# The order of VectorE's work in the embedding loop of a transformer tower, and where the extremes of the normalised rows are taken

## The diff under test

VectorE's program in the embedding loop becomes three pieces: `summed` (additions, statistics, variances), `normalised` and `extremes`. `summed(0)` runs first; then each turn of the loop runs `normalised(b)`, `summed(b + 1)` and `extremes(b)`, and the last batch's `normalised` and `extremes` stand behind the loop. Inside `summed`, the operations of neighbouring pairs of tiles alternate, and each waits for the one instruction whose result it reads (`until`). `xn` has eight buffers. `extremes` reduces one batch of `xnT` into `xext`, and the next block reduces `xext`.

```diff
--- before.py
+++ after.py
@@ -51,6 +51,11 @@
         if seen is not None:
             self.eng.sem_inc(seen, 1)
 
+    def until(self, n, seen=None):
+        self.eng.wait_ge(self.sem, self.base * self.per + n if self.per else self.base + n)
+        if seen is not None:
+            self.eng.sem_inc(seen, 1)
+
     def go(self, ins):
 
         self.n += 1
@@ -128,6 +133,7 @@
         stX = ExitStack()
         sbX, _, _ = alloc(stX)
         xnT = sbX("xnT", [CH, 2, T], F32)
+        xext = sbX("xext", [CH, 2, 2, B], F32)
         with ExitStack() as st:
             sb0, ps0, sem0 = alloc(st)
             posb = sb0("posb", [P, TPB, C], F32)
@@ -151,7 +157,7 @@
             mv = sb0("mv", [P, TPB, 2], F32)
             std = sb0("std", [P, TPB], F32)
             rstd = sb0("rstd", [P, TPB], F32)
-            xn = sb0("xn", [P, 2, C], F32)
+            xn = sb0("xn", [P, TPB, C], F32)
             tps = [ps0(f"tps{k}", [CH, 2, 256]) for k in range(2)]
             gps = [ps0(f"gps{k}", [P, 2, C]) for k in range(4)]
             s_ld = sem0("e_loaded")
@@ -233,43 +239,82 @@
                     for q in range(4):
                         w = slice(q * T // 4, (q + 1) * T // 4)
                         v.tensor_scalar(srow[:, w], srow[:, w], sel[:, 0:1], None, ALU.is_equal).then_inc(s_oh, 1)
-                    PER = 2 * HB + 2 * TPB + 2
                     first = ch.n
-                    with v.Fori(0, B) as b:
-                        ch = Chain(v, s_ch, b * PER + first)
-                        for u in range(HB):
+                    ADD, PER = 2 * HB + 2 * TPB + 1, 2 * HB + 2 * TPB + 4
+
+                    def summed(b, ch, seen):
+                        done = {}
+
+                        def e(u):
+                            v.wait_ge(s_seg, b * HB + u + 1)
+                            if u >= 2:
+                                ch.until(done["h", u - 2], seen)
+                            ch.go(v.tensor_tensor(e1[:, u % 2, :, :], gps[u][:, :, :], posb[:, 2 * u:2 * u + 2, :], ALU.add))
+                            done["e", u] = ch.n
+
+                        def h(u):
                             p = 2 * (u % (EB // 2))
-                            step = b * HB + u
-                            v.wait_ge(s_seg, step + 1)
                             v.wait_ge(s_gath[u % (EB // 2)], b * 32 + 32)
-                            ch.link(v.tensor_tensor(e1[:, u % 2, :, :], gps[u][:, :, :], posb[:, 2 * u:2 * u + 2, :], ALU.add))
-                            ins = v.tensor_tensor(h0[:, ds(b * TPB + 2 * u, 2), :], e1[:, u % 2, :, :],
-                                                  tokb[:, p:p + 2, :], ALU.add)
-                            ch.link(ins)
+                            ch.until(done["e", u], seen)
+                            ch.go(v.tensor_tensor(h0[:, ds(b * TPB + 2 * u, 2), :], e1[:, u % 2, :, :], tokb[:, p:p + 2, :],
+                                                  ALU.add))
+                            done["h", u] = ch.n
+
+                        def stats(u):
+                            ch.until(done["h", u], seen)
                             v.sem_inc(s_used, 1)
                             for t in (2 * u, 2 * u + 1):
                                 ch.go(v.bn_stats(bst[:, t, :], h0[:, ds(b * TPB + t, 1), :].rearrange("p a c -> p (a c)")))
-                        ch.join()
-                        v.sem_inc(s_seen, 1)
+                        e(0)
+                        e(1)
+                        for u in range(HB):
+                            h(u)
+                            if u + 2 < HB:
+                                e(u + 2)
+                            if u:
+                                stats(u - 1)
+                        stats(HB - 1)
+                        ch.join(seen)
                         for u in range(TPB):
                             ch.go(v.bn_aggr(mv[:, u, :], bst[:, u, :]))
-                        ch.join()
-                        ch.link(v.tensor_scalar(mv[:, :, 1], mv[:, :, 1], EPS, None, ALU.add))
+                        ch.join(seen)
+                        ch.link(v.tensor_scalar(mv[:, :, 1], mv[:, :, 1], EPS, None, ALU.add), seen)
                         v.sem_inc(s_var, 1)
+
+                    def normalised(b, ch, seen):
                         v.wait_ge(s_std, b + 1)
-                        ch.link(v.reciprocal(rstd[:, :], std[:, :]))
+                        ch.link(v.reciprocal(rstd[:, :], std[:, :]), seen)
                         for u in range(TPB):
-                            p = u % 2
 
                             v.wait_ge(s_tr, b * TPB + u + 1)
-                            v.tensor_scalar(xn[:, p:p + 1, :], h0[:, ds(b * TPB + u, 1), :], mv[:, u, 0:1],
+                            v.tensor_scalar(xn[:, u:u + 1, :], h0[:, ds(b * TPB + u, 1), :], mv[:, u, 0:1],
                                             rstd[:, u:u + 1], ALU.subtract, ALU.mult).then_inc(s_xn, 1)
+
+                    def extremes(b, ch):
+                        v.wait_ge(s_ev, b * TPB + TPB + 2)
+                        v.sem_inc(s_seen, 1)
+                        rows = xnT[:, :, ds(b * N, N)]
+                        ch.go(v.tensor_reduce(xext[:, 0, :, ds(b, 1)].rearrange("p c a -> p (c a)"), rows, axis=AX.X,
+                                              op=ALU.max))
+                        ch.go(v.tensor_reduce(xext[:, 1, :, ds(b, 1)].rearrange("p c a -> p (c a)"), rows, axis=AX.X,
+                                              op=ALU.min, negate=True))
+                    summed(0, ch, None)
+                    assert ch.n == first + ADD, (ch.n, first + ADD)
+                    with v.Fori(0, B - 1) as b:
+                        ch = Chain(v, s_ch, b * PER + first + ADD)
+                        normalised(b, ch, s_seen)
+                        summed(b + 1, ch, s_seen)
+                        extremes(b, ch)
                     assert ch.n == PER, (ch.n, PER)
+                    ch = Chain(v, s_ch, (B - 1) * PER + first + ADD)
+                    normalised(B - 1, ch, None)
+                    extremes(B - 1, ch)
+                    ch.join()
 
                 @block.tensor
                 def _(pe):
                     pe.wait_ge(s_const, 3)
-                    pe.sem_inc(s_tr, 2)
+                    pe.sem_inc(s_tr, TPB)
 
                     def segments(b, u):
                         step = b * HB + u
@@ -286,8 +331,8 @@
                         p = u % 2
                         pe.wait_ge(s_xn, b * TPB + u + 1)
                         pe.wait_ge(s_ev, b * TPB + u + 1)
-                        pe.transpose(tps[p][:, 0, 0:P], xn[:, p, 0:CH], ident[:, :])
-                        pe.transpose(tps[p][:, 1, 0:P], xn[:, p, CH:C], ident[:, :]).then_inc(s_tr, 1)
+                        pe.transpose(tps[p][:, 0, 0:P], xn[:, u, 0:CH], ident[:, :])
+                        pe.transpose(tps[p][:, 1, 0:P], xn[:, u, CH:C], ident[:, :]).then_inc(s_tr, 1)
 
                     for u in range(HB):
                         segments(0, u)
@@ -306,7 +351,7 @@
                         act.activation(std[:, :], mv[:, :, 1], ACT.Sqrt).then_inc(s_std, 1)
                         for u in range(TPB):
                             p = u % 2
-                            act.wait_ge(s_tr, b * TPB + u + 3)
+                            act.wait_ge(s_tr, b * TPB + u + TPB + 1)
                             act.activation(xnT[:, :, ds((b * TPB + u) * P, P)], tps[p][:, :, 0:P],
                                            ACT.Copy).then_inc(s_ev, 1)
 
@@ -355,8 +400,8 @@
                 def _(v):
                     ch = Chain(v, s_ch)
                     ch.link(v.memset(g2[:, :], -3e38))
-                    ch.link(v.tensor_reduce(cst[:, :, 0], xnT[:, :, :], axis=AX.X, op=ALU.max))
-                    ch.link(v.tensor_reduce(cst[:, :, 1], xnT[:, :, :], axis=AX.X, op=ALU.min, negate=True))
+                    ch.link(v.tensor_reduce(cst[:, :, 0], xext[:, 0, :, :], axis=AX.X, op=ALU.max))
+                    ch.link(v.tensor_reduce(cst[:, :, 1], xext[:, 1, :, :], axis=AX.X, op=ALU.max))
                     ch.link(v.tensor_tensor(cst[:, :, 2], cst[:, :, 0], cst[:, :, 1], ALU.max))
                     v.wait_ge(s_ld, 16)
                     ch.link(v.tensor_reduce(cst[:, :, 3], ws[:, :, :], axis=AX.X, op=ALU.max, apply_absolute_value=True))
```

## The program it belongs to

```python
h = segm_table[seg] + pos[None] + token_table[tok]        # (8, 1024, 192)
x = (h - mean(h, -1)) / sqrt(var(h, -1) + 1e-5)
gmax = maximum(abs(x).max(axis=(0, 1)), 1e-8)             # per channel
wmax = maximum(abs(qkv_w).max(axis=0), 1e-8)
cs = 2.0 ** round_ln(gmax ** 0.35 / wmax ** 0.65)
xq = fq_act(x / cs)        # needs the least and the greatest x / cs
...                        # qkv product, attention, projection, experts
```

## Baseline

| what | before |
|---|---|
| time, median of 3 | 5246.68 us (5245.25 to 5248.32) |
| profiled execution: its own time, and its span | 5249.61 us, 5248.0 us |
| VectorE busy, whole kernel | 4499.4 us (86%) |
| TensorE busy, whole kernel | 4142.0 us (79%) |
| VectorE busy from 34 to 122 us (88 us of the embedding loop) | 65.06 us |
| TensorE busy in the same stretch | 38.79 us |
| ScalarE busy in the same stretch | 28.45 us |
| VectorE busy from 139.0 to 173.5 us | 34.43 us |
| granted TensorE clock in these stretches | 1.00 |
| granted TensorE clock, mean over the span | 0.603 |

### Profiler output for the unedited kernel

The page is one execution under the profiler, slowest core; times in us unless marked ns, Lnnn a source line. Parts: engine busy times, 40 slices in busy tenths (PEclk is TensorE's granted clock), DMA queues, the critical chain, the costliest instruction groups (busy, mean ns, idle before and its releaser), DMA issues. The chain is left out here.

```text
span 5248.0 us, 71905 instructions
## 1 busy us (share of the span) xinstructions
PE 4142.0 (79%) x17358; PEld 1690.6 (32%) x17359; DVE 4499.4 (86%) x8828; ACT 3516.5 (67%) x3611; POOL 793.9 (15%) x853
## 2 busy tenths in 40 slices
PE   3376778787688888888888888888888725899999
PEld 1122111111122222222222222222222225776678
DVE  6853999999999999999999999999999985435555
ACT  2155444444399999999999999999999932111111
POOL 5000222222100000000000000000000020630045
PEclk9975555555555555555555555555555555899999
DMA  3012000000023333333333333333333306212233
GB/s 56 6 29 46 7 7 7 7 7 7 6 66 77 75 79 75 76 80 75 77 78 76 79 76 76 79 76 76 79 76 76 81 10 182 83 61 77 77 98 99
DMA packets 914557, 324.98 MB, mean 62 GB/s; under 512 B 829109, under 2 KB 900959, under 8 KB 914207
## 3 DMA queue, kind: packets, MB, share of 16 engines
q1 hardware_dynamic: 893000, 283.40, 22.7%
q0 software_dynamic: 21504, 40.93, 2.9%
HBM read 61.52 MB, written 61.36 MB: 23 GB/s over the span
## 5 line engine op out<-in xcount | busy, mean ns | idle before, releaser
L974 PE MATMUL rem<-lev,ident 128*128 128x512 f16 x1536 | 952.2, 620 | 443.3 <-ACT sq L1022 442.6
L1078 DVE SCALAR_TENSOR_TENSOR ex<-sq,sc,pw 128x1024 f32<-128x1024 f32 x768 | 982.4, 1279 | 40.8 <-ACT sq L1022 21.2
L975 PE MATMUL rem<-halv,mident 128*128 128x512 f16 x1536 | 973.4, 634 | 0.0
L1040 ACT ACTIVATE ex<-ex,esum 128x1024 f32<-128x1024 f32 x768 | 876.8, 1142 | 0.0
L1022 ACT ACTIVATE sq<-rem,sc 128x1024 f32<-128x1024 f32 x768 | 847.6, 1104 | 8.1 <-PE rem L975 8.1
L1054 ACT ACTIVATE rat<-ex 128x2048 uint16<-128x2048 f32 x384 | 733.7, 1911 | 19.6
L985 PE MATMUL scp<-st 16*128 16x512 f16 x1536 | 723.1, 622 | 26.8 <-DMA st<-qk_scr 26.3
L713 ACT ACTIVATE dab<-sdf 128x1024 f32<-128x1024 f32 x384 | 393.2, 1024 | 510.8 <-PE sdf L691 510.8
L739 DVE CUSTOM_DVE_ANT_0 sums<-sps,dab 128x512 f32<-128x512 f32 x768 | 515.7, 732 | 19.4 <-ACT dab L713 19.4
L974 PEld LDWEIGHTS rem<-lev,ident 128*128 128x128 f16 x1536 | 195.6, 127 | 1039.3 <-ACT sq L1022 767.9
L1068 DVE TENSOR_SCALAR a<-scp,sc,nbst 128x1024 int16<-128x1024 f32 x384 | 513.5, 1337 | 5.6 <-PE scp L985 5.6
(11 more groups left out here) (276 smaller groups left out, 5650.5 us busy)
## 6 DMA issues: line engine op xcount, KB each, us to landing
xs_scr<-zero SPq DMA_DIRECT2D x17, 768.0 KB, 6.7
xr<-xs_scr SPq DMA_DIRECT2D x136, 96.0 KB, 1.9
ys_scr<-yo SPq DMA_DIRECT2D x136, 96.0 KB, 1.6
qk_scr<-qk SPq DMA_DIRECT2D x128, 48.0 KB, 1.7
st<-qk_scr SPq DMA_DIRECT2D x96, 64.0 KB, 2.0
st<-qk_scr POOLq DMA_DIRECT2D x96, 64.0 KB, 2.3
trb<-rmu SPq DMA_TRANSPOSE x384, 3.7
x_scr<-xT SPq DMA_DIRECT2D x16, 384.0 KB, 3.5
```

What stands on the lines that cost most here:

```text
L974: pe.matmul(rem[:, cs], ident16[:, :], lev[m % 2][:, t, cs], start=True, stop=False)
L975: ins = pe.matmul(rem[:, cs], mident[:, :], halv[m % 2][:, t, cs], start=False, stop=True)
L1040: act.activation(ex[m][:, t, :], ex[m][:, t, :], ACT.Ln, scale=esum[m][:, 1, t:t + 1]).then_inc(s_ln, 1)
L1078: v.scalar_tensor_tensor(out=ex[m][:, t, :], in0=sq[t][:, :], scalar=s(KAPPA), in1=pw2[m][:, t, :].bitcast(BF16), op0=ALU.add, op1=ALU.mul ...
```

## Forecast, written ahead of the run

VectorE was taken to set the end of the embedding loop. Savings of 20.7 us, less 2.1 for reductions in pieces and 5.0 for the `ws` load, gave 13.6 us off 5246.7: 5233 us, between 5226 and 5243.

## Measured

Change in run time: -0.35%.

The changed kernel takes 5228.07 us (median of 7 runs, 5227.16 to 5230.03) against 5246.57 us for the kernel before in runs of the same session: 18.5 us less, a ratio of 0.9965 with a 95% interval of 0.9954 to 0.9976.

The account below looks back on a forecast made before the run.

Parts of the forecast that it names:

- VectorE sets the end in the loop: In the embedding loop VectorE was said to set the end, yet to stop for others, 12.7 us before the normalised rows.
- Seven batches shrink by 2.95 us each, and the extremes put 4.56 us into each: Embedding loop: 3.25 us less waiting per batch, 2.95 after two remaining dependences; reductions return as pieces of 2.28 us each.
- the cost of a dependence, 0.15 us: VectorE's additions and statistics: each step directly following the one it waits for costs 0.15 us (4.7 us over 30 pairs).
- The first batch gains nothing, so seven count: Embedding loop: the first batch's additions run ahead of any other work, so only seven batches gain, 20.7 us in all.
- The load of `ws` is laid bare: Behind the loop: the load of `ws`, 5.1 us to landing, loses the reductions that hid it; nearly 5 us of waiting appear.
- The reductions come back in pieces, for 2.1 us more: Reductions of `xnT`: sixteen pieces over 2048 elements at 2.28 us take 36.5 us against 34.4, adding 2.1 us.
- The strongest way to the other side, VectorE's own instruction stream: Some thirty more non-data instructions a batch at 0.069 us could return 16.6 us, giving 5250 us; given little weight.

## Afterwards

### Why the prediction came true, and which of its terms missed

The main cause of the 18.5 us is that VectorE no longer waits for TensorE to release one of two `xn` buffers, 11.4 us of idle time in the kernel before. The kernel before with eight buffers for `xn`, and nothing else changed, took 5233.39 against 5248.85 us (ratio 0.9970, interval 0.9960 to 0.9980), and the next stage's reduction of the weights `ws` started 16.2 us earlier, against 18.55 us for the whole change. The changed kernel with only two buffers took 5245.05 against 5248.85 us, which the times do not tell from no gain.

The second part, the alternation of neighbouring pairs, matters as much within the changed kernel: with each pair's additions and statistics in turn again, and eight buffers kept, it took 5245.46 against 5248.85 us. It shortens the additions and statistics of a batch by 1.62 us, an estimated 13 us over eight batches, and the extremes in the loop cover the 2.7 us of waiting for the square root. The change gives some 12 us of this back: the load of the weights `ws` is laid bare for 4.5 us, gaps of 3.8 and 2.8 us appear in VectorE's own instruction stream, and the reductions take 0.8 us more. By this estimate about 4 us are left, and 4.1 us is what the changed kernel with only two buffers gained by the start of the next stage's reduction.

The prediction was 13.6 us less than before, 5233 us; measured were 18.5 us less and 5228 us, inside its range of 5226 to 5243. The mechanism held, but not every step of it. Point by point:

- **VectorE sets the end in the loop.** Confirmed. With less waiting, and with the extremes now inside the loop, its busy share rose from 74% to 90%, and no other engine came to limit it, apart from one wait of 0.6 us for gathered rows.
- **Seven batches shrink by 2.95 us each, and the extremes put 4.56 us into each.** The net growth of a batch was forecast as 1.6 us and is 1.0 us. From `rstd` to the next batch's first addition the prediction took off the idle time of 1.59 us; the stretch fell from 4.97 to 2.87 us, 2.1 us. From the first addition to the aggregation it took off 1.03 us; it fell from 8.14 to 6.52 us, 1.62 us. From the aggregation to `rstd` it added 4.56 and took off 0.34 us; it grew from 1.18 to 5.91 us, 4.73 us, of which 4.40 are the two reductions.
- **The term that was mis-sized first is the cost of a dependence, 0.15 us.** That is only the visible gap. In the trace of the kernel before, a second addition mostly starts 0.69 to 0.71 us after the start of the first addition, which it reads (69.83 to 70.53); in the changed kernel, an addition that waits for nothing just begun starts 0.48 us after the one ahead (51.35 to 51.83): the independent one begins before the one ahead has ended, and the overlap of about 0.08 us is lost with every wait. In the same way eight normalised tiles in a row take 2.41 us, where four pairs with waits between took 0.67 + 0.81 + 0.82 + 0.81 = 3.11 us of busy time.
- **The first batch gains nothing, so seven count.** This step failed. Its additions alternate as all others do, and its `rstd` came at 30.3 instead of 32.3 us. Its normalised rows gain as well: from `rstd` to the second batch's first addition passed 5.02 us before and 3.42 us after. The batch whose rows gain almost nothing is the last, since its transposes and evacuations set the end there: from `rstd` to the first reduction behind it passed 6.58 us before and 6.29 us after. For the buffers the count of seven came out right by luck, and for the additions it should have been eight. The 2.0 us of the first `rstd` and the smaller growth of the seven periods between the first and the last `rstd` (8.2 us against 11.3) are the 5 us by which the time came out lower.
- **The load of `ws` is laid bare.** Confirmed, 4.54 us against nearly 5. Loading it ahead moved the next stage forward by 3.0 us; the other 1.5 us went to the copies of the segment row, which landed that much later with the load issued right behind them.
- **The reductions come back in pieces, for 2.1 us more.** Sixteen pieces start 2.20 us apart and not 2.28, again by overlap: 35.2 us against 34.4, so 0.8 us more. With both reductions over all of `xnT` left behind the loop, the next stage began only 2.15 us earlier than with the change. So having the extremes in the loop is no source of the gain. By the trace it costs 2.15 us, and the times do not tell that from nothing: it lays the load of `ws` bare for 4.5 us, but it covers the wait for the square root (4.9 us in all without it, 0.3 us with it) and some of the wait for gathered rows (1.7 against 0.6 us).
- **The strongest way to the other side, VectorE's own instruction stream.** Not decisive: the loss of 16.6 us did not come. But it is not nothing, as the sum had it on the strength of 1.4 us of idle time before the first additions. After a wait for a result that has only just come, the instructions that move no data show: 0.54 us before each batch's first reduction and mostly 0.36 us before its normalised rows, 3.8 and 2.8 us in all. In the last batch, whose normalised rows stand behind the loop with fixed addresses and without an increment behind the wait, that second gap is 0.04 us (138.80 to 138.84). With the additions and statistics of each pair in turn, the gap between two of them was 0.25 us with an increment of a counter behind the wait and 0.15 us without it, and the whole kernel was 3.4 us below the kernel before with these increments and 7.8 us below it without them.

The alternation of the pairs was worth more inside the changed kernel than its gaps say: with it undone, the next stage began 15.9 us later, where the gaps that came back add up to about 12 us (7.5 us before the second additions and 7.3 us before the statistics, less the 2.3 us before the first additions that went, and less 0.6 us for gathered rows). The rest is lost overlap. 4.0 of the 15.9 us are the increments, which alternation hides and order in turn does not.

What stays open: why the addition of epsilon to the variances took 312 instead of 172 ns on average in the kernel in turn without the increments, and which of the instructions between a wait and the next operation make up the 0.54 us before a batch's first reduction.

### What to carry to other kernels

When a fast engine writes for a slower one through two buffers and has other work to go on to, look first at the depth of the buffers: a change of six lines here was worth 16 us, and all the rest of the change by itself 4. Price a dependence between two instructions of one engine from start to start in the trace, since the overlap that it takes away does not show as idle time. And before shortening a long instruction, look at what is being loaded beneath it.

### What the runs showed of the hardware

- Two VectorE additions of 128x384 in fp32 start 0.47 to 0.48 us apart when the second does not wait for the first, though each lasts 0.54 us, and 0.69 to 0.71 us apart when it does. The Trainium skill, VectorE: DVE Perf Modes, section The DRAIN you can't avoid, reports that eight chained copies took the same time with a semaphore after each as with one after the last. For the additions of this kernel the traces show otherwise: with the additions and statistics of each pair made to follow each other by semaphores, a batch's stretch of them took 8.75 instead of 6.52 us, and without the increments behind the waits still 7.99 us (51.61 to 59.60).
- One increment of a semaphore between a wait and the next operation added 0.1 us when VectorE had nothing left to do (gaps of 0.25 against 0.15 us before the second additions, 0.24 against 0.15 us before the statistics). The gap of 0.15 us before the statistics still holds another increment, so this is no price of every increment.
- The load of `ws`, 768 KB, landed 5.1 to 5.3 us after its issue in every run in which it stood at the start of the second block; in the one run in which it was issued right behind the nine small copies of the segment row, VectorE waited 9.6 us for these instead of 7.6 to 8.1 us.
